# Norm statistics of an 8-core macaron block: fewer summing matmuls in the first feed-forward call, more in the second, and VectorE's squares moved ahead of a weight tile's last add

### Which function is being tuned?

```python
def layernorm(x):                       # over the 1024 features
    return (x - mean(x)) / sqrt(var(x) + 1e-5)

def qlora_linear(x, q, scale, bias, la, lb):
    w = (q / 7.5 - 1.0) * repeat(scale, 16, axis=1)
    return x @ w.T + bias + (x @ la.T) @ lb.T

def ffn(h):                             # three blocks, weights 2*blk and 2*blk+1
    for blk in range(3):
        y = qlora_linear(h, ...[2 * blk])
        y = gelu(layernorm(y) * gamma + beta)
        h = qlora_linear(y, ...[2 * blk + 1]) + h
    return h

x = x + 0.5 * ffn(layernorm(x))         # first call
x = x + mamba2_mixer(layernorm(x))      # the mixer between the calls
x = x + 0.5 * ffn(layernorm(x))         # second call
```

### What was edited?

In the first call, a first-linear phase with n < 10 now squares both halves of the unit's chunks before the last of its four weight adds, and no longer behind it. For units N = 3 to 9, VectorE adds the squares of each half down from four chunks to one, and PE sums two chunks where it summed eight; for these units the summing follows output chunk 2 of phase (2, N-1), and no longer output chunk 1. In the second call, the input norms L = 10 and 11 no longer have chunks added by VectorE ahead of the matmuls; PE sums all eight chunks of the values and all eight of the squares.

```diff
@@ pe_ln
-        if L >= 10:
-            for h in range(2):
-                e.wait_ge(s["hs"], 4 * (L - 10) + 2 * h + 2)
-                mm = e.matmul(out=bank(5), lhsT=onesb_sb[:], rhs=hsum[:, h * 1024:h * 1024 + 512],
-                              start=h == 0, stop=h == 1)
-            mm.then_inc(s["lsum"], 1)
-            for h in range(2):
-                e.wait_ge(s["lq"], 4 * (L - 10) + 2 * h + 2)
-                mm = e.matmul(out=bank(6), lhsT=onesb_sb[:], rhs=lsq[:, h * 2048:h * 2048 + 512],
-                              start=h == 0, stop=h == 1)
-            mm.then_inc(s["lsqm"], 1)
-            return
@@ pe_stat
+    def qpair(N):
+
+        return N - 3 if 3 <= N < 10 else N - 5 if N >= 12 else None
+
     def pe_stat(e, N):
...
-        if N >= 12:
+        if qpair(N) is not None:
             for h in range(2):
-                e.wait_ge(s["yq"], 4 * (N - 12) + 2 * h + 2)
+                e.wait_ge(s["yq"], 4 * qpair(N) + 2 * h + 2)
@@ pe_linear
-            if och == 1 + call and which == 2 and n < 11:
+            if which == 2 and n < 11 and och == (1 if qpair(N + 1) is None else 2):
                 pe_stat(e, N + 1)
@@ dve_sq
-        if N >= 12:
+        if qpair(N) is not None:
             q = sqb[:, h * 2048:(h + 1) * 2048]
-            k = 4 * (N - 12) + 2 * h
+            k = 4 * qpair(N) + 2 * h
@@ dve_ffn
-                if n < 2 and call == 1:
-                    dve_ln_pairs(e, 10 + n)
                 for i in range(4):
...
                         dve_deq_mean(e, k0 + i)
+                        if i == 3:
+                            dve_sq(e, N, 0)
+                            dve_sq(e, N, 1)
                         dve_deq_add(e, k0 + i)
...
-                dve_sq(e, N, 0)
-                dve_sq(e, N, 1)
+                if call or n >= 10:
+                    dve_sq(e, N, 0)
+                    dve_sq(e, N, 1)
```

More of the change, by code:

```diff
@@ L36 @@
         "wof0", "wof1", "wof2", "wof3", "wocc", "wosc", "womm", "wocen", "wost0", "wost1", "oscl",
-        "asp0", "asp1", "yq", "hs", "lq", "cvmm", "xbs", "cdl0", "cdl1", "cdl2", "wo2", "wo3", "wo4")
+        "asp0", "asp1", "yq", "cvmm", "xbs", "cdl0", "cdl1", "cdl2", "wo2", "wo3", "wo4")
 def build_program():
@@ L136, in build_program @@
     qf = qi[:].bitcast(F32)
-    hsum = la_sb[:]
     nwb = scb[:].bitcast(BF16)[:, 0:2 * D]
@@ L925, in dve_sq @@
                             op=OP.add).then_inc(s["yq"], 1)
[L927 to L949, removed]
     def dve_norm(e, N, h):
```

### Where does the old version spend its time?

How to read it: one execution, slowest core, us unless ns; L and a number is a source line. 1 busy time by engine, 2 the same in 40 slices (tenths; PEclk the granted TensorE clock), 3 DMA queues, 4 the chain that set the end, 5 groups by cost and what they waited for, 6 DMA issues and landing times.

```text
span 1556.5 us, 24922 instructions; the slowest of 8 cores (1539.8 to 1556.5 us)
## 1 busy us (share of the span) xinstructions
PE 1413.6 (91%) x7267; PEld 632.4 (41%) x7267; DVE 963.1 (62%) x1236; ACT 814.5 (52%) x1165; POOL 405.9 (26%) x553
## 2 busy tenths in 40 slices
PE   2688899999888887999999999999889899999997
PEld 0233344444444333444444444444334344444443
DVE  4766656666796666478636863776658744434546
ACT  3355444544554665576437643764444654554642
POOL 0011111211222352536623663355342000000000
PEclk9799999999999998999999999999999999999988
DMA  9666485578743643333452355345616001400054
GB/s 283 204 158 148 109 172 140 137 187 212 235 154 125 192 121 117 106 93 116 146 164 84 113 159 156 96 119 171 216 55 195 29 0 55 135 1 1 22 156 174
DMA packets 89895, 204.44 MB, mean 131 GB/s; under 512 B 12404, under 2 KB 21912, under 8 KB 87800
## 3 DMA queue, kind: packets, MB, share of 16 engines
q1 hardware_dynamic: 73976, 148.99, 32.0%
q0 software_dynamic: 14336, 52.21, 12.6%
q10 hardware_dynamic: 1456, 1.67, 0.4%
HBM read 171.99 MB, written 53.87 MB: 145 GB/s over the span
## 4 chain that ended last, share of the span: by engine, by line
PE 74%; DVE 9%; issue 7%; ACT 4%; DMA 4%; DVEq 0%; ACTq 0%; SPq 0%; POOL 0%; POOLq 0%
PE ps L499 37%; PE ps L573 14%; PE ps L725 7%; PE ps L584 3%; PE ps L695 2%; DMA wi<-winb 2%; PE ps L431 1%; PE ps L646 1%; PE ps L647 1%; ACT ybuf L1416 1%; PE ps L411 1%; PE ps L417 1%; DMA ybuf<-lar 1%; DVE hb L838 1%; PE ps L452 1%
## 5 line engine op out<-in xcount | busy, mean ns | idle before, releaser
L499 PE MATMUL ps<-hb,wbuf 128*128 128x512 bf16 x1536 | 358.2, 392 | 20.5 <-DVE hb L838 10.8
L499 PE MATMUL ps<-ybuf,wbuf 128*128 128x512 bf16 x1536 | 349.6, 385 | 11.9 <-DVE hb L963 4.2
L573 PE MATMUL ps<-hb,wi 128*128 128x512 bf16 x1120 | 269.3, 389 | 17.1 <-DMA wi<-winb 8.4
L499 PEld LDWEIGHTS ps<-hb,wbuf 128*128 128x128 bf16 x1536 | 150.8, 100 | 220.1 <-issue 64.7
L499 PEld LDWEIGHTS ps<-ybuf,wbuf 128*128 128x128 bf16 x1536 | 150.8, 99 | 202.9 <-issue 41.5
L1399 ACT ACTIVATE ybuf<-ps,bc_sb 128x512 bf16<-128x512 f32 x192 | 128.5, 683 | 174.7 <-PE ps L499 174.4
L963 DVE SCALAR_TENSOR_TENSOR hb<-ps,bc_sb,hb 128x512 bf16<-128x512 f32 x192 | 140.2, 746 | 98.1 <-PE ps L499 97.8
L573 PEld LDWEIGHTS ps<-hb,wi 128*128 128x128 bf16 x1120 | 109.9, 100 | 156.5 <-issue 39.8
L1416 ACT ACTIVATE ybuf<-ybuf,lnb_sb,lnw_sb 128x512 bf16<-128x512 bf16 x192 | 138.5, 801 | 0.3
L915 DVE TENSOR_TENSOR sqb<-ybuf 128x2048 bf16<-128x2048 bf16 x48 | 57.8, 1221 | 125.5 <-ACT ybuf L1399 125.5
L725 PE MATMUL ps<-yb,wo 128*128 128x512 bf16 x512 | 114.9, 379 | 0.0
(11 more groups left out here) (192 smaller groups left out, 1941.4 us busy)
## 6 DMA issues: line engine op xcount, KB each, us to landing
wi<-winb SPq DMA_DIRECT2D x140, 256.0 KB, 3.1
qi<-wqt SPq DMA_DIRECT2D x32, 512.0 KB, 9.0
xh<-xin SPq DMA_DIRECT2D x16, 1024.0 KB, 10.8
wo<-woutb SPq DMA_DIRECT2D x64, 256.0 KB, 3.8
wdq<-wbuf POOLq DMA_DIRECT2D x48, 256.0 KB, 7.2
wbuf<-wdq SPq DMA_DIRECT2D x48, 256.0 KB, 6.6
out<-xh POOLq DMA_DIRECT2D x10, 1024.0 KB, 6.7
cd<-cdgb SPq DMA_DIRECT2D x72, 128.0 KB, 2.1
```

Of the source, the lines that this page charges most:

```text
L499: mm = e.matmul(out=bank(G % 3), lhsT=wtile(call, w, dc)[:, och * 128:och * 128 + 128], rhs=hchunk(dc, t) if which == 1 else ychunk(n, dc) ...
L573: mm = e.matmul(out=ubank(u), lhsT=wslot(u)[:, dc * 128:(dc + 1) * 128], rhs=hchunk(dc, t), start=dc == 0, stop=dc == 7)
```

### What were the times without the change?

| | before |
|---|---|
| time, median of 3 runs | 1552.85 us (1551.48 to 1554.89) |
| profiled execution, slowest core | 1558.36 us |
| span of the profile (core 1) | 1556.5 us |
| spans of the 8 cores | 1539.8 to 1556.5 us |
| PE busy | 1413.6 us (91%) |
| DVE busy | 963.1 us (62%) |
| ACT busy | 814.5 us (52%) |
| mean granted TensorE clock, core 1 | 0.962 |

### What did the forecast say?

PE was taken to bound both feed-forward calls. The terms -9.9 + 3.9 + 2.6 gave -3.4 us, with 0.7 us taken back for small collisions: 1550.2 us, range 1545.5 to 1555.5.

### What happened to the run time?

Change in run time: +0.59%.

The changed kernel takes 1559.2 us in the median of 20 runs, against 1551.5 us for the kernel before. The ratio is 1.0059, with a 95% interval of 1.0044 to 1.0074: slower by about 9 us. Some runs of every kernel lie far above the rest, by up to about 25 us or by more than 50 us; the ratios leave out the latter and only some of the former, so an interval is wide where a chip had many of these, and there the median of the runs without them is given too.

A forecast was written before the change was run, and what follows sets the result against it.

The forecast's parts named there:

- The saved summing matmuls: First call, units 3 to 9: 42 of 88 summing matmuls, 0.236 us each, leave PE's stream, so 9.9 us go.
- small collisions: First call: the late weight add collides with the bank readout, for which 0.7 us of the gain is taken back.
- The three late weights: First call, starts of (2,0), (2,4) and (2,8), whose weight is only just complete: 3.9 us more together.
- At (2,4): Square, chunk adds and weight add follow the last eviction at 254.75 us; PE starts near 258.7, not 256.26: 2.4 us more.
- strongest way to the other side: Waits at (2,0), (2,4), (2,8), some 4 us, drop the clock; 2.3 us lost at each, about 1557 us; slower 0.20.
- At (2,8): First call: PE meets VectorE's later preparation work anyway, so the late weight was put at only 0.8 us.
- At (2,0): First call: the late weight there, with no chunk adds ahead of it, was put at 0.7 us.
- The second call: 24 more summing matmuls are 5.2 us on PE, about 2.6 hidden behind waits it had anyway; 2.6 us left.

### Why was the prediction wrong?

The forecast was 1550.2 us, a small gain, within 1545.5 to 1555.5; it came out at 1559.2, slower by 0.59%. The main cause is that in three phases of the first call the last add of a weight tile now stands behind two squares, and TensorE opens the very next phase with that weight. With this order alone, nothing else changed, the kernel took 1559.1 us against 1550.5 (ratio 1.0065). With only these three put back in the changed kernel it took 1552.1 against 1550.5 (1.0014), some 7 us less than the change.

A phase (2,n) below is the second linear of unit n in the first call; the late weights are those that (2,0), (2,4) and (2,8) read. Single waits and matmul groups are those of core 1. Point by point:

- **The saved summing matmuls** were put at 9.9 us. They gave 1.3 us in each of the five phases where nothing else changed (31.9 to 30.6 us in three of them); taken so for all seven it is 9.1. Right, a little large. The adds that stand in for them are hidden work for VectorE only because the squares come first: with all squares back behind the weight add the same phases took 32.1 us and the saving was gone. A further 0.7 us that the sum held for small collisions was not isolated by any run.
- **The three late weights** were put at 3.9 us: 2.4 at (2,4), 0.8 at (2,8), 0.7 at (2,0). This is the step that failed. They cost 5.3, 4.4 and 3.7 us, 13.4 together (the phases grew by 4.0, 3.1 and 3.7, and the first two hold 1.3 us each that their own saved matmuls gave). Two things were wrong in it: the clock was left out of the sum, and at (2,8) and (2,0) the wait was taken as nearly hidden.
- **The clock.** At (2,4) the wait itself was forecast well: 2.4 us more, and it grew from 1.77 to 4.62, 2.9 more. (The operations that the prediction adds up there end at 258.4 us and not 258.7; the rest is the step from the add's end to the matmuls, 0.44 us in the profile of before.) What the sum left out is that the 24 matmuls behind the wait took 7.76 us and not 5.35, with a granted clock of 0.65 in 8 us where it had been 1.00; at (2,8) they took 7.91. Behind these two waits the clock fell on all 8 cores, and before the change on none. With 16 matmuls put into the idle time of each wait the clock stayed at 1.00, the 24 took 5.34 us at (2,4), and the two phases became 2.6 us shorter each. The prediction named this as its strongest way to the other side and gave it 1557 us; the profile of before already held such a fall behind a wait (24 matmuls in 7.47 us in the second call), and it should have been in the sum. The page "TensorE: Matmul & The Clock Gate" of the Trainium skill, section "Part 1: The HAM clock gate", states that a block that watches how busy TensorE has been sets its clock, with 1.2 GHz as the idle level. By that rule the longer wait lowers the clock and filling it keeps it up, and the traces agree with both.
- **At (2,8)** the wait was to be absorbed by VectorE's later preparation work. In the profile of before that work took long only because one of its small operations stood 3.58 us beside a GpSimd multiply. In the changed kernel this operation takes 0.17 us, since the multiply starts later. The wait grew from 1.69 to 4.46 us, 2.8 more, and the slower matmuls added 2.6; of these 5.4 us only 1.0 was absorbed. The rows before, then after (timelines, core 1):

```profile
387.42 3.60 POOL L1689 TENSOR_TENSOR wbuf<-wbuf,nwc_sb 128x2048 f32<-128x2048 f32 x1 [0.53 <-ACT scb L1425]
387.47 3.58 DVE L994 TENSOR_SCALAR cbh<-cbh 128x18 f32<-128x18 f32 x1
```

```profile
387.62 0.17 DVE L961 TENSOR_SCALAR cbh<-cbh 128x18 f32<-128x18 f32 x1
...
388.06 7.91 PE L490 MATMUL ps<-ybuf,wbuf 128*128 128x512 bf16 x24 [4.46 <-DVE wbuf L873]
...
389.84 3.60 POOL L1658 TENSOR_TENSOR wbuf<-wbuf,nwc_sb 128x2048 f32<-128x2048 f32 x1
```

- **At (2,0)** one square ahead of the add was put at 0.7 us. But ScalarE runs behind there: in the changed kernel its last readout ends at 103.1 us, 1.5 us after TensorE's last matmul of the phase before, and the square needs it, while before the change the add did not. TensorE's wait went from 1.69 to 4.38 us, 2.7 more (first row before, second after). On the four cores where the clock had already fallen here before the change the phase grew by 2.7 to 3.1 us, and on the four where it fell only with the change by 4.4 to 4.8.

```profile
104.05 5.30 PE L499 MATMUL ps<-ybuf,wbuf 128*128 128x512 bf16 x16 [1.69 <-ACT ybuf L1399]
```

```profile
106.02 5.30 PE L490 MATMUL ps<-ybuf,wbuf 128*128 128x512 bf16 x16 [4.38 <-DVE wbuf L873]
```

- **The second call** was put at +2.6 us, half of its 24 added matmuls hidden behind waits. It took 37.8 us and not 35.2 up to the second unit's first linear, +2.6, also with this part of the change alone. Right in size, and in the main in its way: TensorE's waits in the call's first 100 us shrank from 8.4 to 6.5 us, 1.9 less and not 2.6. Among them are the one for the squares of the call's first unit, from 2.57 to 1.84, and one for a readout by VectorE in the next phase, from 1.76 to 0.82. The 24 matmuls at the lower clock also took 7.03 us and not 7.47; these 0.4 us the prediction had not reckoned with, and to that extent the exact agreement is luck.

The terms as the traces have them are -9.1 + 13.4 + 2.6 = +6.9 us. The medians differ by 7.7 us and the ratio gives 9 (1.0044 to 1.0074 is 6.8 to 11.5 us), so up to some 2 us are not placed; the mixer's time, 676.5 to 680.3 us in the median over the cores, varies by as much from profile to profile.

### What carries over to other kernels?

When an operation is moved ahead on an engine, ask which instruction it delays and who waits for that one first; the same reordering made a saving of 1.3 us possible in a phase whose weight was wanted later, and cost 3.7 to 5.3 us in one whose weight was wanted at once. A longer idle stretch of TensorE may be paid twice, as wait and as slower matmuls behind it: where the profile shows one such fall, put it into the sum for every wait that grows as long. An operation that looks slow may only have been held up by a neighbour, and then it is no cover to hide a wait behind.

### What did the runs show of the hardware that was not expected?

- The same wait does not always cost the same clock. With the squares put back behind the weight add in the three phases whose weight is wanted at once, TensorE waited 1.84 us at (2,4) on most cores; in one run of that kernel the clock fell behind it on 4 of 8 cores and in another on 5 of 8. At (2,8) of the same kernel it fell on all 8 behind 1.69 us of waiting, which in the kernel before left it at 1.00 on all 8. On core 1 the 24 matmuls behind it took 7.03 us in one run and 5.34 in the other. In the kernel before, 1.77 us of waiting at (2,4) left the clock at 1.00 on all 8 cores (16 matmuls in 3.61 us), and 1.69 us at (2,0) was followed by a fall on 4 of 8. Waits of 3.14 us and more, at any of the three phases, were followed by a fall on every core in every profile read. What decides it at the short waits is open.
- Matmuls whose output nobody reads shortened two phases by 2.6 us each, since they kept the clock up.
- VectorE's square of two SBUF operands took 4.63 us and not 1.22 while a GpSimd multiply of 3.79 us ran. The page "SBUF — State Buffer" of the Trainium skill, section "SBUF: two separate sides", states that the two engines share a port pair that one holds for a whole instruction; the trace agrees, since the square ends 1.08 us after the multiply (375.37 + 3.79 = 379.16, 375.61 + 4.63 = 380.24), close to its own length.
